# Feed-forward mixture by pairs of units, the second layer as four 64x64 quadrants

## The diff under test

The second layer no longer multiplies with a block-diagonal 128x128 weight, but with the two experts' 64x64 weights by themselves: four products for two units, in the four quadrants of the array. For that the second unit of a pair has its experts' rows exchanged: its first layer writes expert e into half 1 - e, with bias and scale exchanged in the same way. The loop goes by pairs of units; one signal stands for both second layers. The first activation has four buffers (over the attention's probabilities, which are free by then) instead of three. The gates come in pair 3 (units 6 and 7; before, units 4 and 5), the spread of the next normalisation after the loop, its variance in the last pair. The high parts of chunk 1's tokens move from GpSimd to VectorE and the low parts ahead of the gate's softmax; VectorE's work on the convolution table moves ahead of all gating. 48 products of 96 columns in a later filler become 24 of 192.

```diff
-        SPREAD_STEP, LOGIT_STEP, EXP_STEP, GATE_STEPS = 1, 2, 2, [4, 5]
-        THIRD = {9: [0, 1], 11: [2, 3], 13: [4, 5], 15: [6, 7]}
+        SPREAD_STEP, LOGIT_STEP, EXP_STEP, GATE_STEP = 0, 1, 1, 3
+        THIRD = {4: [0, 1], 5: [2, 3], 6: [4, 5], 7: [6, 7]}
-        LN2_STEPS = [12, 13, 15]
+        LN2_STEPS = [6, 7]
...
@@ scalar
             def relu1(u):
-                if u >= 3:
-                    act.wait_ge(z2_done, u - 2)
-                act.activation(h1[:, u % 3, :], ps[:, FFN_Z1[u % 2], :], ACT.Relu, bias=bn_shift[:, p:p + 1],
-                               scale=bn_scale_in[:, p:p + 1]).then_inc(h1_ready, 1)
+                if u >= H1_RING:
+                    act.wait_ge(z2_done, u // NHALF - 1)
+                shift, scale = 2 * NP * h + p, NP * h + p
+                act.activation(h1[:, u % H1_RING, :], ps[:, FFN_Z1[h], :], ACT.Relu,
+                               bias=bn_shift[:, shift:shift + 1],
+                               scale=bn_scale_in[:, scale:scale + 1]).then_inc(h1_ready, 1)
...
-            for u in range(NU):
-                if u + 2 < NU:
-                    relu1(u + 2)
-                relu2(u)
+            for v in range(NPAIR):
+                if v + 1 < NPAIR:
+                    relu1(NHALF * (v + 1))
+                    relu1(NHALF * (v + 1) + 1)
+                if v == GATE_STEP:
+                    ...                       # the gates, transposed
+                relu2(NHALF * v)
+                relu2(NHALF * v + 1)
+                if v == EXP_STEP:
+                    ...                       # the softmax's exponential
+                if v == GATE_STEP:
+                    ...                       # the gates, spread over the rows
+                if v == LN2_STEPS[0]:
+                    ln_square(2, 0)
+                    ln_copy_out(2, 0)
+                if v == LN2_STEPS[1]:
+                    ln_inverse_root(2, 0)
...
@@ vector
             ln_apply(1, 1)
+            dve.wait_ge(ln_out, 2 * 1 + NT)
+            token_high(1)
+            token_low(1)
             ...                               # the gate's softmax
-            token_low(1)
-            for u in range(6):
-                gated(u)
             ...                               # seven steps for the table
-            for u in range(6, 10):
+            for u in range(8):
                 gated(u)
             y1_sum(0)
-            for u in range(10, 12):
-                gated(u)
-            for u in range(12, 14):
+            for u in range(8, 14):
                 gated(u)
             ln_refine(2, 0)
             ln_widen(2, 0)
             for u in range(14, NU):
                 gated(u)
             ln_apply(2, 0)
             y1_sum(1)
...
@@ tensor
+                for part in range(2):
+                    weights, tokens = w1_parts[:, part, 128 * p:128 * (p + 1)], chunk(tok_parts[:, h], t)
+                    if h == 0:
+                        last = pe.matmul(ps[:, FFN_Z1[h], :], weights, tokens, start=(part == 0), stop=(part == 1))
+                    else:
+                        for e in range(2):
+                            last = pe.matmul(ps[half(1 - e), FFN_Z1[h], :], weights[:, half(e)], tokens,
+                                             start=(part == 0), stop=(part == 1))
+                last.then_inc(z1_done, 1)
-            def ffn2(u):
-                t, p, h = UNITS[u]
-                pe.wait_ge(h1_ready, u + 1)
-                if u >= 2:
-                    pe.wait_ge(h2_ready, u - 1)
-                pe.matmul(ps[:, FFN_Z2[u % 2], :], F("w2")[:, 128 * p:128 * (p + 1)], h1[:, u % 3, :],
-                          start=True, stop=True).then_inc(z2_done, 1)
+            def ffn2(v):
+                t, p, _ = UNITS[NHALF * v]
+                pe.wait_ge(h1_ready, NHALF * (v + 1))
+                if v >= 1:
+                    pe.wait_ge(h2_ready, NHALF * v)
+                for h in range(NHALF):
+                    at = NP * C * h + C * p
+                    for rows in range(2):
+                        out = rows if h == 0 else 1 - rows
+                        last = pe.matmul(ps[half(out), FFN_Z2[h], :], F("w2")[half(rows), at:at + C],
+                                         h1[half(rows), (NHALF * v + h) % H1_RING, :], start=True, stop=True)
+                last.then_inc(z2_done, 1)
...
-            for u in range(NU):
-                if u + 2 < NU:
-                    ffn1(u + 2)
-                ffn2(u)
+            for v in range(NPAIR):
+                if v + 1 < NPAIR:
+                    ffn1(NHALF * (v + 1))
+                    ffn1(NHALF * (v + 1) + 1)
+                ...                           # v == 3: transposes of the gates
+                ffn2(v)
+                ...                           # v == 0: spread (1, 1); 1: logits; 3: gates over the rows
+                ...                           # v == 6: ln_centre(2, 0)
-                if u == LN2_STEPS[1]:
+                if v == LN2_STEPS[1]:
                     ln_variance(2, 0)
-                if u == LN2_STEPS[2]:
-                    ln_spread(2, 0)
-                for v in THIRD.get(u, []):
+                for third in THIRD.get(v, []):
                     for h in range(NHALF):
-                        ffn3(NHALF * v + h)
+                        ffn3(NHALF * third + h)
+            ln_spread(2, 0)
...
-            keep_clock_narrow(1, 48, 96)
+            keep_clock_narrow(1, 24, 192)
```

More of the change, by code:

```diff
@@ L65 @@
 EARLY = ["centre", "mean", "ident", "wq", "wk", "wv", "wp", "bias", "bn"]
-EARLY_W = [128, 2, 128, 128, 128, 128, 128, 4, 5 * 2 * NP]
+EARLY_W = [128, 2, 128, 128, 128, 128, 128, 4, 5 * 3 * NP]
 EARLY_FIRST = 258
@@ L138, in metaformer @@
         tn = sb("tn", [128, COLS])
-        bn_var, bn_scale = sb("bn_var", [128, 2 * NP]), sb("bn_scale", [128, 2 * NP])
-        bn_shift, bn_tmp = sb("bn_shift", [128, 2 * NP]), sb("bn_tmp", [128, 2 * NP])
+        bn_var, bn_scale = sb("bn_var", [128, 3 * NP]), sb("bn_scale", [128, 3 * NP])
+        bn_shift, bn_tmp = sb("bn_shift", [128, 3 * NP]), sb("bn_tmp", [128, 3 * NP])
         ones = sb("ones", [128, 128])
@@ L147, in metaformer @@
         tok_parts = a_sb[:, 0:NJ, :].bitcast(f16).rearrange("p (h j) n -> p h (j n)", h=NHALF)
-        bn_scale_in = sb("bn_scale_in", [128, NP])
+        bn_scale_in = sb("bn_scale_in", [128, NHALF * NP])
         gate = sb("gate", [128, 6, 2, NE])
@@ L159, in metaformer @@
         gate_b = sb("gate_b", [128, NP, PIX])
-        h1, h2 = sb("h1", [128, 3, CH]), sb("h2", [128, 2 * NP, CH])
+        H1_RING = 4
+        h1, h2 = probs_t[:, :, :, :].rearrange("p r m n -> p r (m n)"), sb("h2", [128, 2 * NP, CH])
         y1 = xn
@@ L361, in _ @@
             bias_parts(b2_parts, M("b2"), POOL_CSEL)
[L363 to L367, removed]
             pool.wait_ge(kernel_ready, 1)
@@ L483, in _ @@
                     act.wait_ge(in_ffn, 16)
-                    act.activation(h1[:, 0, :], F("w1"), ACT.Square,
+                    act.activation(chunk(tn, 0), F("w1"), ACT.Square,
                                    accum_out=w1_norm[:, 0:1]).then_inc(norm_ready, 1)
@@ L507, in relu1 @@
                     act.wait_ge(bn_ready, 2)
-                if u >= 3:
-                    act.wait_ge(z2_done, u - 2)
-                act.activation(h1[:, u % 3, :], ps[:, FFN_Z1[u % 2], :], ACT.Relu, bias=bn_shift[:, p:p + 1],
-                               scale=bn_scale_in[:, p:p + 1]).then_inc(h1_ready, 1)
+                if u >= H1_RING:
[4 more added lines that the diff above has]
+                               scale=bn_scale_in[:, scale:scale + 1]).then_inc(h1_ready, 1)
             def relu2(u):
                 t, p, h = UNITS[u]
-                act.wait_ge(z2_done, u + 1)
+                act.wait_ge(z2_done, u // NHALF + 1)
                 if u >= UT:
                     act.wait_ge(h2w_ready, u - UT + 1)
-                act.activation(h2[:, u % UT, :], ps[:, FFN_Z2[u % 2], :], ACT.Relu,
+                act.activation(h2[:, u % UT, :], ps[:, FFN_Z2[h], :], ACT.Relu,
                                bias=bn_shift[:, NP + p:NP + p + 1],
@@ L537, in _ @@
                                    ).then_inc(gate_tready, 1)
-                if u == GATE_STEPS[1]:
+                relu2(NHALF * v)
+                relu2(NHALF * v + 1)
+                if v == EXP_STEP:
+                    act.wait_ge(gate_shift, 1)
+                    act.activation(gate[:, 2], gate[:, 1], ACT.Exp).then_inc(gate_exp, 1)
+                if v == GATE_STEP:
                     for a in range(2):
@@ L543, in _ @@
                                        ps[:, GATE_BANK[a], :], ACT.Copy).then_inc(gate_bready, 1)
-                if u == LN2_STEPS[0]:
+                if v == LN2_STEPS[0]:
                     ln_square(2, 0)
                     ln_copy_out(2, 0)
-                if u == LN2_STEPS[1]:
+                if v == LN2_STEPS[1]:
                     ln_inverse_root(2, 0)
```

(41 more changed lines are left out.)

## The computation

```python
def _L0_ffn_ref(x, Wr, br, W1, b1, g1, be1, m1, v1, W2, b2, g2, be2, m2, v2, Wo, bo):
    def _bn(h, g, b, m, v):
        return g * (h - m) * jax.lax.rsqrt(v + BN_EPS) + b
    feat = jnp.mean(x, axis=0)
    w = jax.nn.softmax(feat @ Wr + br, axis=-1)          # a gate per pixel and expert
    h = jnp.einsum('bfd,edh->bfeh', x, W1) + b1          # 8 experts, 64 x 64 each
    h = jax.nn.relu(_bn(h, g1, be1, m1, v1))
    h = jnp.einsum('bfeh,ehk->bfek', h, W2) + b2
    h = jax.nn.relu(_bn(h, g2, be2, m2, v2))
    y = jnp.einsum('bfeh,ehd->bfed', h, Wo) + bo
    return jnp.einsum('bfed,fe->bfd', y, w)

x = x + _L0_conv_ref(_ln_c(x), ...)        # attention over 256 pixels, 64 channels
t = _to_tokens(x)
t = t + _L0_ffn_ref(_ln_t(t), ...)         # the part that is changed
x = _from_tokens(t, x)
x = x + _L1_conv_ref(_ln_c(x), ...)        # 7x7 involution
t = _to_tokens(x)
t = t + _L1_ffn_ref(_ln_t(t), ...)         # top-2 mixture of 8 experts
x = _from_tokens(t, x)
```

## Baseline

| | before |
|---|---|
| median of 3 runs | 142.96 us (142.79 to 143.21) |
| profiled execution, its own time | 143.24 us |
| its span | 141.4 us |
| granted TensorE clock | 1.0 |
| busy: PE (TensorE matmul) | 130.4 us, 92% |
| busy: VectorE (DVE) | 84.3 us, 60% |
| busy: ScalarE (ACT) | 78.4 us, 55% |
| busy: GpSimd (POOL) | 32.1 us, 23% |

### Profiler output for the unedited kernel

How to read it: one execution, slowest core, us unless ns; L and a number is a source line. 1 busy time by engine, 2 the same in 40 slices (tenths; PEclk the granted TensorE clock), 3 DMA queues, 4 the chain that set the end, 5 groups by cost and what they waited for, 6 DMA issues and landing times.

```text
span 141.4 us, 2730 instructions
## 1 busy us (share of the span) xinstructions
PE 130.4 (92%) x1020; PEld 72.1 (51%) x1020; DVE 84.3 (60%) x232; ACT 78.4 (55%) x163; POOL 32.1 (23%) x56
## 2 busy tenths in 40 slices
PE   6999899999999999999999797989999998997991
PEld 2374767575554554333353276877766862222220
DVE  1373567867636156897543613657774795981871
ACT  3263289685537969977583163727704389525300
POOL 5499881000000080009900000000000000066000
PEclk9999999999999999999999999999999999999999
DMA  4980000000000000000000000000000000000101
GB/s 112 432 352 0 0 0 7 0 2 0 0 0 0 5 0 0 0 0 2 0 5 0 0 0 0 0 7 0 5 5 7 0 0 0 0 5 0 40 34 74
DMA packets 1309, 3.87 MB, mean 27 GB/s; under 512 B 144, under 2 KB 272, under 8 KB 1296
## 3 DMA queue, kind: packets, MB, share of 16 engines
q1 hardware_dynamic: 1008, 3.28, 6.2%
q10 hardware_dynamic: 288, 0.42, 0.8%
HBM read 3.17 MB, written 0.52 MB: 26 GB/s over the span
## 4 chain that ended last, share of the span: by engine, by line
PE 78%; DVE 11%; ACT 6%; issue 3%; DVEq 0%
PE ps L1182 9%; PE ps L1049 8%; PE ps L1027 6%; PE ps L1196 6%; PE ps L1032 5%; PE ps L1092 5%; PE ps L1405 4%; PE ps L1378 4%; PE ps L1167 4%; ACT a_sb L592 3%; PE ps L1040 3%; PE ps L1328 3%; PE ps L1103 2%; PE ps L1120 2%; PE ps L1264 2%
## 5 line engine op out<-in xcount | busy, mean ns | idle before, releaser
L1182 PE MATMUL ps<-h,ffn_sb 128*128 128x512 f32 x32 | 16.4, 599 | 0.0
L1049 PE MATMUL ps<-idle 128*128 128x512 bf16 x48 | 14.5, 415 | 1.2 <-DVE idle L620 1.2
L592 ACT ACTIVATE a_sb<-ps,moe_sb 128x512 f32<-128x512 f32 x16 | 10.0, 687 | 8.3 <-PE ps L1378 8.2
L510 ACT ACTIVATE h<-ps,bn_shift,bn_scale_in 128x512 f32<-128x512 f32 x16 | 12.2, 768 | 4.2 <-PE ps L1167 4.1
L800 DVE TENSOR_TENSOR windows<-h,gate_b 128x512 f32<-128x512 f32 x16 | 10.8, 718 | 6.0 <-ACT h L518 4.1
L421 ACT ACTIVATE sq<-ps 128x512 f32<-128x512 f32 x8 | 4.8, 597 | 16.9 <-PE ps L1027 16.8
L518 ACT ACTIVATE h<-ps,bn_shift,bn_scale 128x512 f32<-128x512 f32 x16 | 12.3, 770 | 3.3 <-PE ps L1182 2.9
L978 DVE TENSOR_TENSOR windows<-a_sb,ps 128x512 f32<-128x512 f32 x16 | 10.3, 683 | 5.3 <-issue 3.7
L395 POOL TENSOR_SCALAR top<-top 128x8 f32<-128x8 f32 x1 | 0.2, 198 | 52.8 <-ACT top L597 52.8
L1167 PE MATMUL ps<-a_sb,w_parts 128*128 128x512 f16 x32 | 9.5, 380 | 0.3 <-ACT h L510 0.2
L1405 PE MATMUL ps<-windows,moe_sb 128*64 128x512 f32 x32 | 9.6, 617 | 0.1
(11 more groups left out here) (224 smaller groups left out, 244.7 us busy)
## 6 DMA issues: line engine op xcount, KB each, us to landing
ffn_sb<-in_ffn SPq DMA_DIRECT2D x1, 968.0 KB, 6.2
moe_sb<-in_moe SPq DMA_DIRECT2D x1, 718.0 KB, 8.3
x_sb<-in_x SPq DMA_DIRECT2D x2, 256.0 KB, 3.7
out<-centred SPq DMA_DIRECT2D x2, 256.0 KB, 2.0
conv_sb<-in_conv SPq DMA_DIRECT2D x1, 490.0 KB, 7.0
early_sb<-in_early ACTq DMA_DIRECT2D x1, 278.0 KB, 4.4
early_sb<-in_early ACTq DMA_DIRECT2D x1, 129.0 KB, 3.5
```

The lines of the kernel that those rows point to most:

```text
L510: act.activation(h1[:, u % 3, :], ps[:, FFN_Z1[u % 2], :], ACT.Relu, bias=bn_shift[:, p:p + 1], scale=bn_scale_in[:, p:p + 1]).then_inc(h1 ...
L592: act.activation(hg[:, u, :], ps[:, MOE_Z[u // NHALF][h], :], ACT.Gelu, bias=M("b1")[:, p:p + 1]).then_inc(hg_ready, 1)
L1049: pe.matmul(ps[:, bank, :], idle[:, 0:128], idle[:, :], start=True, stop=True)
L1182: pe.matmul(ps[:, FFN_Z2[u % 2], :], F("w2")[:, 128 * p:128 * (p + 1)], h1[:, u % 3, :], start=True, stop=True).then_inc(z2_done, 1)
```

## Timing with the edit

New time over old: 1.011, so slower.

| | before | after |
|---|---|---|
| median, 4 runs each | 143.07 us (142.79 to 143.21) | 145.8 us (144.42 to 147.43) |
| ratio at full clock | | 1.011, 95% interval 1.0062 to 1.0159 |
| span of the profiled execution | 141.4 us | 145.2 us |
| busy: PE | 130.4 us | 129.8 us |
| busy: DVE, ACT, POOL | 84.3, 78.4, 32.1 us | 85.5, 78.2, 30.1 us |

The change is slower by 1.1%.

The account below looks back on a forecast made before the run. ScalarE was taken to bound the feed-forward stage's first half, TensorE the part with third layers. 3.8 - 1.1 - 0.8 = 1.9 us, less 0.3 us of waits, gives 1.6 us gained: 141.4 us, range 139.9 to 142.9.

Parts of the forecast that it names:

- the pair-wise waits: Feed-forward stage, loop by pairs of units: waits by pairs were to cost some 0.3 us.
- the losses of the tail: End of the feed-forward stage: 1.1 us for the later spread and about 0.8 us for the later variance.
- The four quadrants overlap, a pair's second layer costs about 1.02 us.: Second layer on TensorE: four quadrants run together, so two units' second layer falls from 1.98 to about 1.02 us.
- 0.96 us less of TensorE's time per pair.: Second layer on TensorE: each pair of units saves 0.96 us, 7.7 us over eight pairs.
- Nothing in the first four pairs, 3.8 us in the last four.: Feed-forward stage: ScalarE paces the first four pairs, so no gain; the last four can gain 4 x 0.96 = 3.8 us.
- The spread behind the last third layer costs 1.1 us.: Before the y1 sum: spread and application add 0.60 + 0.68 us, 0.60 us leave TensorE's queue earlier; 1.1 us with hand-overs.
- The later variance holds up the last gatings by 0.8 us.: VectorE, last two units: variance a pair later and root refined before their gating, costing about 0.8 us.
- Nothing beyond the stage.: Behind the y1 sum: the prediction counted no gain or loss there.
- The way to the other side, 144.5 us by quadrants that overlap only two by two.: Strongest slower case: second layer costs what it did, longer tail and pair-wise waits remain, about 144.5 us; slower 0.17.

## Review

### Why the prediction was wrong

The prediction was 141.4 us, in a range of 139.9 to 142.9 us, and faster with a chance of 0.73. Measured were 145.8 us, or 144.4 to 144.7 us at full clock: slower by 1.1%.

**The main cause.** The quadrants gain more than was hoped, but what moved with them costs more still. With both layers as full products in the same order by pairs, and with two of the losses below mended, the kernel took 146.79 us (one run at full clock) against 142.39 us with quadrants and 142.66 us before. The order by pairs makes a pair's second layer wait for both second ReLUs of the pair before it, and with what moved beside it takes about 1.9 us of this gain away in the first four pairs, and three things in and behind the stage's tail take the rest and more. VectorE refines the next normalisation's root ahead of the last two gatings: putting the gatings first took the time from 144.7 to 143.2 us. VectorE also applies that normalisation, whose spread now comes late, ahead of the last y1 sum: with the sum first the time fell from 142.4 to 140.3 us. And the new number of instructions on TensorE puts a break of 0.93 to 1.48 us into the open in the involution: 15 fewer filler products took the time from 144.7 to 143.3 us. With these three mended, and the quadrants and the order by pairs kept, the kernel took 140.31 us against 142.66 us before (ratio 0.983).

The step of the prediction that failed most is the price of the pair-wise waits, put at 0.3 us; the losses of the tail were put too low as well, and the break at nothing. Step by step:

- *The four quadrants overlap, a pair's second layer costs about 1.02 us.* Right: its records take 1.09 us, and the next product starts 1.02 us after the first. The Trainium skill, "TensorEngine Tiling (Array Packing)", section Tiling Modes, lists 64x64 as four independent tiles; the trace agrees.
- *0.96 us less of TensorE's time per pair.* Too large: 0.49 us, by a kernel with the same order and full products (2.60 against 2.11 us from start to start). The estimate compared recorded durations, whose last part overlaps with the next product: two full second layers last 1.88 us there but let the next product start after 1.72 us, so the second layer itself saves 0.70 us. And the first layers beside it grew from 0.88 to 1.09 us, where full, half and quadrant products now alternate. The same section of that page says that a change of tiling mode drains TensorE. The growth fits that, although no run here isolates it.
- *Nothing in the first four pairs, 3.8 us in the last four.* The sum was near by luck, and both parts were wrong. Full products in the new order made the stage 4.5 us longer (39.67 against 35.17 us): 2.7 us of it in the first four pairs and 1.8 us in the last four. In the first four, ScalarE then waits 0.57 to 0.94 us at every pair, because a pair's second layer has to wait until both second ReLUs of the previous pair are done; with quadrants these waits come to 0.3 us together.
- *Pair-wise waits cost 0.3 us.* This is the term that was missed most. Over the same 23 instructions of ScalarE at the stage's start, 14.0 to 14.1 us of busy time in each kernel, the kernel before takes 15.85 us, the one with full products by pairs 17.76 us and the one with quadrants 15.06 us. The order by pairs, with what else was moved in that stretch, costs 1.9 us; the quadrants give back 2.7 us, so that only 0.8 us are gained there. The order was not tried alone. The times agree with it: to the slowdown of 144.66 - 142.84 = 1.8 us add the quadrants' 4.6 us, take off the late sum's 1.9 us (both held against their own runs of the kernel before) and the other two losses' 2.3 us (144.66 - 142.39), and 2.2 us are left. About 0.4 us of these lie outside the span: time less span is 1.84 us in the profiled execution before (143.24 - 141.4) and 2.23 us in that after (147.43 - 145.2), and 2.2 to 2.3 us in the other runs of the changed kernel; why is open.
- *The spread behind the last third layer costs 1.1 us.* Right in kind, too small: with the sum ahead of the application the stage was 1.52 us shorter and the time 2.1 us (1.9 us against its own runs before), the rest of which lies outside the stage. The kernel before has the same order on VectorE, but there the application ended at 79.51 us, ahead of the last third layer that the sum awaited until 80.08 us, so it cost nothing.
- *The later variance holds up the last gatings by 0.8 us.* Right in kind, half the size: 1.5 us by the times, 1.87 us by the stage in the two traces. TensorE's idle 1.77 us behind it came ahead of a fall of the clock to 0.50 from 79 to 82 us in the profile of the changed kernel. With that stretch filled no run of four had a fall, and the time at full clock stayed at 144.7 us.
- *Nothing beyond the stage.* Missed: the break in the involution. Against a kernel with 15 fewer fillers it cost 1.3 us by the times and 0.8 us by the traces, from the sum's product to the end. Against the kernel before, which has a break of 0.19 us of its own, that stretch is 0.4 us longer with a break of 0.93 us and 1.0 us longer with one of 1.48 us (60.88 and 61.45 against 60.48 us).
- *The way to the other side, 144.5 us by quadrants that overlap only two by two.* The number came out at full clock by chance, the mechanism did not: they overlap four by four. What came true of it is the longer tail and the wait by pairs.

### What to carry to other kernels

When a change shortens one engine's products, follow the other engines' queues to the last result of the stage: here two lines in VectorE's program order were worth 1.5 and 2.1 us, together nearly as much as the quadrants' 4.4 us. When two signals become one, look for the engines that then work in turn instead of side by side: here the second layers and the second ReLUs of a pair. Take a product's cost from start to start and not from its duration. A long run of tiny products later in the program can stall at a place that depends on how many instructions stand before it, so look there in both traces, and hold the count when an experiment adds or removes products.

### What the runs showed of the hardware

- A run of 256 products of 64 columns, which TensorE issues every 15 ns (192 in 2.89 us), broke off for 0.93, 1.01 and 1.48 us after 185 products in three kernels with the same number of products ahead of it, waiting for nothing that the profile shows. With 15 products fewer ahead, one kernel had a pause of some 0.3 us after 199 products, behind the full-width product that follows number 192, and three had none of note; the kernel before, with 24 recorded products fewer, has 0.19 us after 204. So the place goes by the count of instructions, and the length varies. The Trainium skill, "Runtime: NRT & Kernel Launch", section Instruction fetch mechanics, says that instructions come in blocks of 256 by the engine's own queue and that crossing a block is mostly hidden. By that rule the break would be a block that arrived late, which no run here shows by itself; where it stood among small products it was not hidden.
- The granted clock fell to 0.50, the 1.2 GHz level, from 79 us on, after TensorE had been idle for 1.77 us (from 76.78 to 78.55 us) in the profiled run of the changed kernel. By their mean clocks it fell in 2 of 4 runs of that kernel, and in 6 of 10 with fewer fillers, whose trace has the same idle stretch and the same fall. It fell in 3 of 10 runs with the gatings first, which shorten the idle time, in none of 10 with fewer fillers as well, in none of 4 with the stretch filled, and in 3 of 4 with full products. So the same program falls in some runs and not in others; what tips it was not settled.
- Going between full, half and quadrant products seems to have a price, of some 0.37 us a pair by this estimate: a pair takes 2.11 us from start to start, where the two first layers at the pace of full products take 0.88 us and a second layer at twice that pace would take 0.86 us (half of 1.72), 1.74 us in all. That the difference is the alternation was not isolated.
